# One exponential per head, with the negated maximum as its bias, in the softmax of layer 1

### What is the reference?

```python
x = x + tanh(g_xattn[0]) * L0_xattn(layernorm(x), ctx)      # 16 heads
x = x + tanh(g_ffn[0])   * L0_ffn(layernorm(x))             # 8 experts, top 1, hidden 1024
x = x + tanh(g_xattn[1]) * L1_xattn(layernorm(x), ctx, ctx, mask)
x = x + tanh(g_ffn[1])   * L1_ffn(layernorm(x))             # 8 experts, top 1, hidden 256

def L1_xattn(q, k, v, mask, ...):
    ...
    scores = einsum('bhsd,bhtd->bhst', qh, kh) * scale
    scores = scores + mask[:, None, :, :] * -1e9
    attn = softmax(scores, axis=-1)
    out = einsum('bhst,bhtd->bhsd', attn, vh)
```

### What was edited?

In layer 1 the subtraction of the maxima (128 x 616) is replaced by a negation of the eight maxima in place. ScalarE takes eight exponentials of 77 elements, each with the negated maximum of its head as the bias. The tile of the maxima gets two halves, used in turn by the units. Layer 0 keeps its subtraction and its single exponential.

```diff
-                   ... [P, TPB], [P, TPB], [P, TPB], [P, 2 * HG], [P, 16],
+                   ... [P, TPB], [P, TPB], [P, TPB], [P, 4 * HG], [P, 16],
...
                 def exp_unit(b, u):
                     n = U * b + u
                     act.wait_ge(A["sub_done", L], n + 1)
-                    act.activation(p_sb[u % 2][:, 0:8 * Z], p_sb[u % 2][:, 0:8 * Z], ACT.Exp).then_inc(A["exp_done", L], 1)
+                    p = p_sb[u % 2]
+                    if L == 0:
+                        act.activation(p[:, 0:8 * Z], p[:, 0:8 * Z], ACT.Exp).then_inc(A["exp_done", 0], 1)
+                        return
+                    for h in range(8):
+                        at = u % 2 * 8 + h
+                        ins = act.activation(p[:, h * Z:(h + 1) * Z], p[:, h * Z:(h + 1) * Z], ACT.Exp, bias=mx[:, at:at + 1])
+                    ins.then_inc(A["exp_done", 1], 1)
...
-                    m8 = mx.rearrange("p (g k) -> p g k", g=2)
+                    m8 = mx[:, u % 2 * 8:u % 2 * 8 + 8].rearrange("p (g k) -> p g k", g=2)
                     wait(dve, A["sub_done", L], n)
+                    if L == 1:
+                        sm_chain.link(dve.tensor_reduce(m8, src, AX, ALU.max))
+                        dve.tensor_scalar(m8, m8, -1.0, None, ALU.mult).then_inc(A["sub_done", 1], 1)
+                        return
                     sm_chain.link(dve.tensor_reduce(m8, src, AX, ALU.max))
                     dve.tensor_tensor(dst, src, m8.unsqueeze(3).broadcast_to([P, 2, HG, Z]), ALU.subtract
                                       ).then_inc(A["sub_done", L], 1)
```

More of the change, by code:

```diff
@@ L191, in flamingo_kernel @@
                    [P, PW], [P, PW], [P, PC, P], [P, D], [P, NC, P],
-                   [P, TPB, 6], [P, TPB, 2], [P, TPB], [P, TPB], [P, TPB], [P, 2 * HG], [P, 16],
+                   [P, TPB, 6], [P, TPB, 2], [P, TPB], [P, TPB], [P, TPB], [P, 4 * HG], [P, 16],
                    [P, TPB, D], [P, TPB, 6], [P, TPB, 2], [P, TPB], [P, TPB], [P, GT, E], [P, GT, E], [P, GT, E],
```

### Where does the old version spend its time?

The page is one execution under the profiler, slowest core; times in us unless marked ns, Lnnn a source line. Parts: engine busy times, 40 slices in busy tenths (PEclk is TensorE's granted clock), DMA queues, the critical chain, the costliest instruction groups (busy, mean ns, idle before and its releaser), DMA issues.

```text
span 1005.5 us, 20689 instructions
## 1 busy us (share of the span) xinstructions
PE 883.4 (88%) x6020; PEld 757.3 (75%) x6021; DVE 505.8 (50%) x1274; ACT 492.2 (49%) x1214; POOL 361.4 (36%) x609
## 2 busy tenths in 40 slices
PE   3899999999999539999999999978899998549995
PEld 2677778777777439999999999967787887537774
DVE  1576687677677432222122222124799998533331
ACT  1356556555555224444445444334566665236663
POOL 4233323543542521111111111120666778533342
PEclk9999999999999869999999999999899999769998
DMA  4433233333220343110101101023232232143331
GB/s 103 140 83 101 67 70 114 87 88 104 80 53 25 111 141 90 32 38 32 41 29 34 40 26 36 5 54 66 78 83 56 81 91 74 48 126 103 99 98 31
DMA packets 120469, 71.83 MB, mean 71 GB/s; under 512 B 76749, under 2 KB 114246, under 8 KB 120399
## 3 DMA queue, kind: packets, MB, share of 16 engines
q1 hardware_dynamic: 111519, 52.05, 20.4%
q0 software_dynamic: 6816, 16.92, 4.7%
q10 hardware_dynamic: 2064, 2.00, 0.6%
HBM read 48.39 MB, written 24.38 MB: 72 GB/s over the span
## 4 chain that ended last, share of the span: by engine, by line
PE 69%; DVE 9%; POOL 8%; issue 7%; DMA 3%; ACT 2%; ACTq 0%; SPq 0%; POOLq 0%; DVEq 0%
PE ps L1222 18%; PE ps L1233 17%; PE ps L1028 7%; PE ps L997 5%; PE ps L941 4%; POOL slot_rows L561 4%; PE ps L1010 3%; PE ps L1057 3%; PE ps L953 2%; DVE scratch L1329 2%; PE ps L1208 2%; PE ps L956 2%; DVE scratch L1325 2%; PE ps L1082 1%; PE ps L1036 1%
## 5 line engine op out<-in xcount | busy, mean ns | idle before, releaser
L1222 PEld LDWEIGHTS ps<-scratch 128*128 128x128 f32 x1560 | 186.3, 194 | 18.7 <-issue 9.6
L1222 PE MATMUL ps<-scratch 128*128 128x128 f32 x1560 | 193.1, 280 | 5.1 <-ACT scratch L873 4.5
L1233 PE MATMUL ps<-w2sb,scratch 128*128 x780 | 184.6, 383 | 0.5 <-ACT scratch L881 0.5
L881 ACT ACTIVATE scratch<-ps,b1T 128x128 f32<-128x128 f32 x390 | 109.4, 379 | 114.6 <-PE ps L1233 114.2
L1233 PEld LDWEIGHTS ps<-w2sb,scratch 128*128 128x128 f32 x780 | 141.9, 190 | 22.2 <-issue 1.7
L665 POOL DMA_INDIRECT x_between_layers<-scratch,token_i x39 | 38.4, 984 | 263.3 <-DVE scratch L1574 263.3
L1566 DVE TENSOR_SCALAR scratch<-scratch 128x256 f32<-128x256 f32 x78 | 32.7, 419 | 170.6 <-PE ps L1208 155.9
L861 ACT ACTIVATE scratch<-w1sb 128x256 f32 (+1 forms) x117 | 69.5, 625 | 91.0 <-PE ps L1222 71.2
L1028 PE MATMUL ps<-w2sb,scratch 128*128 128x136 f32 x640 | 85.7, 281 | 1.9 <-ACT scratch L711 1.9
L1028 PEld LDWEIGHTS ps<-w2sb,scratch 128*128 128x128 f32 x640 | 80.9, 190 | 6.0 <-issue 2.2
L703 ACT ACTIVATE scratch<-scratch 128x616 f32<-128x616 f32 x96 | 68.7, 716 | 34.0 <-DVE scratch L1330 31.9
(11 more groups left out here) (164 smaller groups left out, 1357.9 us busy)
## 6 DMA issues: line engine op xcount, KB each, us to landing
scratch<-slot_rows SPq DMA_DIRECT2D x78, 130.0 KB, 2.1
w1sb<-in_L_ffn_w_dram SPq DMA_DIRECT2D x16, 512.0 KB, 4.1
w2sb<-in_L_ffn_w_dram SPq DMA_DIRECT2D x13, 512.0 KB, 5.0
xres<-in_x_dram SPq DMA_DIRECT2D x16, 256.0 KB, 5.2
xres<-x_between_layers SPq DMA_DIRECT2D x16, 256.0 KB, 2.9
w1sb<-in_L_ffn_W_dram SPq DMA_DIRECT2D x16, 128.0 KB
w2sb<-in_L_ffn_W_dram SPq DMA_DIRECT2D x16, 128.0 KB
w2sb<-in_L_ffn_w_dram SPq DMA_DIRECT2D x1, 1536.0 KB, 8.7
```

The costliest lines, as they stand in the source:

```text
L881: ins = act.activation(f_hT[:, n, :], ps[:, 2 * r + n // 4, (n % 4) * P:(n % 4 + 1) * P], ACT.Gelu, bias=b1T[:, n, bass.ds(e, 1)])
L1222: ins = pe.matmul(ps[:, 2 * r + n // 4, (n % 4) * P:(n % 4 + 1) * P], w1_tile[:, k, n * P:(n + 1) * P], f_xT[:, k, :], start=(k == 0), sto ...
L1233: ins = pe.matmul(ps[:, 6, 0:D], f_hT[:, k, :], flat(w2sb[:, bass.ds(e * KC + k, 1), :]), start=False, stop=(k == KC - 1))
```

### What were the times without the change?

| | us |
| --- | --- |
| median of 3 runs | 1004.44 (1004.37 to 1004.58) |
| the profiled execution | 1007.36 |
| its span in the profile | 1005.5 |
| TensorE matmul busy in the span | 883.4 (88%) |
| TensorE weight load busy | 757.3 (75%) |
| VectorE busy | 505.8 (50%) |
| ScalarE busy | 492.2 (49%) |
| GpSimd busy | 361.4 (36%) |

### What was expected?

It took ScalarE's order of work to bound layer 1's attention: 3.4 to 3.9 us more per batch, about 1 us absorbed, left 36 to 43 us over some 15 batches. It predicted 1044 us, range 1029 to 1058 us.

### Faster or slower?

The edit cost 2.0% of the run time.

The changed kernel takes 1025.18 us (median of 4 runs, 1022.45 to 1026.13) against 1004.40 us (1003.39 to 1004.58) before: 20.8 us or 2% slower, with a ratio of 1.0205 and a 95% interval of 1.0182 to 1.0227. The prediction had the direction, but with 1044 us and a range from 1029 us it had about twice the loss.

What follows compares the result with a forecast made beforehand.

Steps and rivals of the forecast that it cites:

- ScalarE would set the batch although it had looked idle: Layer 1's attention: ScalarE, busy 27.0 of 40 us, looks free, but its order of work puts the added time on the path.
- longer exponentials push along ScalarE's wait for TensorE's projection of the queries: Layer 1's attention: ScalarE's idle 2.32 us per batch before evicting the query projection moves later and isn't filled.
- the eight exponentials cost 1.7 to 1.9 us more per unit: ScalarE, layer 1: eight exponentials make 2.4 to 2.65 us per unit, adding 3.4 to 3.9 us per batch.
- A straight line through the times of two longer activations: ScalarE: from 711 ns for 616 elements and 386 ns for 154, 77 elements take 0.33 us, back to back perhaps 0.30.
- ScalarE's other waits absorb only about 1 us per batch: Layer 1's attention: besides the wait for the query projection, ScalarE's remaining waits absorb about 1 us of the added time.
- ScalarE's busy time alone, 10.1 to 10.6 us per batch, would exceed the batch: Layer 1's attention: ScalarE's busy 6.7 us per batch becomes 10.1 to 10.6 us, more than the batch's 9.9 us.
- 2.4 to 2.9 us per batch: Layer 1's attention: what is left per batch after the waits absorb their part, 36 to 43 us over some 15 batches.
- VectorE saves about 0.6 us per unit: VectorE, layer 1: loses a subtraction of 0.80 us per unit and gains a negation priced at 0.18 us.

### Why the prediction had the direction right and the size wrong

The forecast was 1044 us, in a range from 1029 to 1058 us; the changed kernel took 1025.18 us against 1004.40 us. The main cause of the measured outcome is that the eight exponentials lengthen ScalarE's fixed round of work past the time per batch that VectorE had set. They hold ScalarE 1.99 us per unit (128 tokens, two to a batch) where one held it 0.61 us, and the mean batch of layer 1's attention grew from 10.22 to 11.59 us. With the eight exponentials alone, the subtraction left on VectorE, the kernel took 1023.12 us; the kernel before took 1004.06 us beside it.

- That ScalarE would set the batch although it had looked idle: right. After the change, the chain of waits of a stretch of this attention has 31.7% in the exponentials and nothing in VectorE among its ten largest lines.
- That longer exponentials push along ScalarE's wait for TensorE's projection of the queries, and hardly fill it, because the projection starts only behind an eviction that ScalarE does after the exponentials: right. The wait was 2.28 us per batch before and 2.09 us after, on average over ten batches. With that eviction moved ahead of the exponentials, the wait went into them, and the changed kernel took 1008.03 us; the same move in the kernel before gave 1003.54 us, that is, nothing.
- That the eight exponentials cost 1.7 to 1.9 us more per unit: too much, it was 1.38 us. This is the larger of the two misses that made the size wrong. A straight line through the times of two longer activations gave 0.33 us for one small exponential, and 0.352 us is what one lasts; but they start 0.25 us apart, so eight take 2.0 us and not 2.4 to 2.65. Also the single exponential held ScalarE for 0.61 us before the next instruction began, not for its 0.71 us. The term was mis-sized by 0.3 to 0.5 us per unit, 0.6 to 1.1 us per batch.
- That ScalarE's other waits absorb only about 1 us per batch: too little, 1.39 us of the 2.76 us was absorbed. In a batch of 9.9 us, such as the one that the prediction read, it was 1.07 us. But the kernel before also had longer batches, such as one of 11.18 us from 763.21 to 774.39, in which VectorE also did the routing of a whole group of batches, and the mean was 10.22 us. After the change all ten batches in the middle last 11.6 us: the routing no longer adds to them. Over these ten, ScalarE's idle time fell from 36.0 to 24.5 us, 1.15 us per batch; most of the rest comes from two evictions that held ScalarE 0.84 and 0.77 us where a wait came behind them before, and 0.72 and 0.65 us now that the next instruction follows at once.
- That ScalarE's busy time alone, 10.1 to 10.6 us per batch, would exceed the batch: wrong. It was 91.4 us over ten batches, 9.1 us each, less than the old batch. Only with its waits of 2.08 and 0.37 us for TensorE does the round come to 11.59 us.
- Put together with the measured terms: 2.76 us less 1.39 us is 1.37 us per batch instead of 2.4 to 2.9 us, 13.7 us over the ten batches in the middle and 21.4 us over the whole stage of 16 batches.
- That VectorE saves about 0.6 us per unit: right in size (over the same ten batches the subtraction took 0.89 us on average and the negation 0.25 us), and lost because VectorE no longer sets the batch. With the maxima negated but never subtracted and a single exponential kept, the kernel took 994.52 us, so the saving was real as long as ScalarE stayed short.

What stays open: with the eviction moved ahead, the changed kernel still takes about 4 us more than the kernel before. Its chain of waits goes through one of the two sets of exponentials of a batch (18.6%) and through TensorE's work from the product with the values to the projection; no run shows what would shorten it further. Nor does a run separate what the column as a bias adds to a small exponential from what the cutting into eight adds, as the runs with eight exponentials had both.

### What carries over to other kernels?

An engine with gaps in it isn't free: walk through one round of its fixed order, add the waits for work that it has itself released, and compare that round with the batch; only the difference absorbs new work. Here the round had 1.39 us to spare on average, and the exponentials took 2.76 us more. Take the length of a batch as the mean of many, as single ones can miss the work that comes only now and then. When work is moved to such an engine, look first at what stands behind it in the queue: here an eviction of 0.58 us that released TensorE's next projection was worth 17 us when it was moved ahead of the exponentials, and nothing while they were short.

### What did the runs show of the hardware?

Small instructions on ScalarE overlap with the next one. The exponential of 77 elements with a column as its bias lasts 352 ns by its own record, but eight in a row, from the start of the first to the start of the instruction behind them, took 1.99 us, 0.25 us each. The large exponential of 616 elements without a bias lasted 0.70 us in one batch (0.711 us on average), and the next instruction began 0.61 us after its start. A cost by durations from these profiles is thus too high by about 0.1 us for each such instruction in a row.

The Trainium skill, on the page "ScalarE: Activation LUTs", section "What ACT_TABLE_LOAD costs", gives an activation with a column as its bias about 280 ns plus 0.833 ns per element, one with immediates 186 ns plus the same, and an overlap of about 93 ns back to back. Worked out from that page, the estimates are 344 ns for one activation of 77 elements with such a column and 251 ns from start to start, and 699 and 606 ns for 616 elements without it; the trace agrees with 352 and 250 ns, and with 711 and 610 ns.

The same skill, on the page "Perfetto Trace Analysis", section "Optimizing Scalar/DVE Operations", says that breaking up instructions can let work be completed sooner if ScalarE isn't saturated but leaves gaps on other engines. Here the trace shows the other side of that: the exponential was broken into eight, nothing could start on the first pieces, as the transposition waits for the last of them, and the eight held ScalarE 1.99 us where the one had held it 0.61 us.
